# PSUM banks dealt out anew in an attention stage, and compressed exponentials in one operation

**Profile.** How to read it: one execution, slowest core, us unless ns; L and a number is a source line. 1 busy time by engine, 2 the same in 40 slices (tenths; PEclk the granted TensorE clock), 3 DMA queues, 4 the chain that set the end, 5 groups by cost and what they waited for, 6 DMA issues and landing times. The chain is left out here.

```text
span 2615.7 us, 32778 instructions; the slowest of 8 cores (2581.8 to 2615.7 us)
## 1 busy us (share of the span) xinstructions
PE 2043.5 (78%) x11820; PEld 1113.5 (43%) x11820; DVE 1407.8 (54%) x1584; ACT 891.4 (34%) x1343; POOL 214.0 (8%) x336
## 2 busy tenths in 40 slices
PE   0226564677767677579999999999999777799997
PEld 0124332565656562234444444444444323344443
DVE  3566186343434332317666767676767477745453
ACT  1247366565656542222333333323211144100000
POOL 0000000000000000000111011101000022211010
PEclk9967876898989898889999999999999899899998
DMA  5875686888787759948888888888654389766652
GB/s 154 265 233 174 128 201 167 186 178 178 173 175 171 175 127 293 279 182 290 290 297 293 284 294 289 296 292 297 224 192 169 119 307 330 265 202 205 217 174 79
DMA packets 113633, 578.24 MB, mean 221 GB/s; under 512 B 13378, under 2 KB 13634, under 8 KB 73154
## 3 DMA queue, kind: packets, MB, share of 16 engines
q0 software_dynamic: 45616, 231.76, 32.4%
q1 hardware_dynamic: 48274, 273.09, 31.8%
q10 hardware_dynamic: 19584, 71.31, 9.3%
HBM read 581.35 MB, written 50.33 MB: 241 GB/s over the span
## 5 line engine op out<-in xcount | busy, mean ns | idle before, releaser
L1318 PE MATMUL pg<-k1r,wgut 128*128 128x512 bf16 x2048 | 452.7, 379 | 0.0
L1318 PE MATMUL pu<-k1r,wgut 128*128 128x512 bf16 x2048 | 452.5, 379 | 0.0
L908 PE MATMUL pw<-wob,wg_b 128*128 128x256 bf16 x2048 | 273.7, 292 | 140.2 <-ACT wcb L1017 95.2
L1495 PE MATMUL pd<-k,wdt 128*128 128x512 bf16 x1536 | 336.2, 382 | 13.9 <-DVE hq L1569 8.1
L1318 PEld LDWEIGHTS pu<-k1r,wgut 128*128 128x128 bf16 x2048 | 200.5, 98 | 241.5
L1318 PEld LDWEIGHTS pg<-k1r,wgut 128*128 128x128 bf16 x2048 | 200.4, 98 | 241.6 <-issue 0.3
L908 PEld LDWEIGHTS pw<-wob,wg_b 128*128 128x128 bf16 x2048 | 205.0, 104 | 190.0 <-issue 156.3
L1334 ACT ACTIVATE gst<-hst 128x1024 f32<-128x1024 f32 x64 | 67.6, 1057 | 577.8 <-DVE hst L1390 577.8
L1495 PEld LDWEIGHTS pd<-k,wdt 128*128 128x128 bf16 x1536 | 151.1, 98 | 199.1 <-issue 20.9
L205 DVE TENSOR_REDUCE ppcol<-ppv 128x1 f32<-128x1024 f32 x128 | 151.9, 1213 | 130.4 <-DMA ppv<-wgu 130.2
L220 ACT ACTIVATE pp_dump<-ppa 128x1024 bf16<-128x1024 f32 x128 | 135.5, 1058 | 147.0 <-DMA ppa<-wgu 141.8
(11 more groups left out here) (205 smaller groups left out, 2176.8 us busy)
## 6 DMA issues: line engine op xcount, KB each, us to landing
wguf<-wgu SPq DMA_DIRECT2D x128, 1024.0 KB, 7.4
ppa<-wgu ACTq DMA_DIRECT2D x128, 512.0 KB, 7.6
ppv<-wgu SPq DMA_DIRECT2D x128, 512.0 KB, 8.8
wds<-wd POOLq DMA_DIRECT2D x64, 1024.0 KB, 9.4
wdf<-wd SPq DMA_DIRECT2D x64, 1024.0 KB, 8.8
wob<-wo POOLq DMA_DIRECT2D x32, 1024.0 KB, 11.9
h_spill<-hst POOLq DMA_DIRECT2D x64, 512.0 KB, 4.7
hq<-h_spill POOLq DMA_DIRECT2D x64, 512.0 KB, 6.7
```

The lines of the kernel that those rows point to most:

```text
L908: mm = t.matmul(pw[:, 0:256], wg_b[ft][:, 128 * i:128 * (i + 1)], wo_b[un % 2][:, 256 * i:256 * (i + 1)], start=i == 0, stop=i == 15)
L1318: mm = t.matmul(heads(bank[:, 512 * th:512 * (th + 1)], 4), wgu_t[k % NWT][:, 128 * c:128 * (c + 1)], k1r4[:, 4 * th:4 * (th + 1), c, :], ...
L1495: mm = t.matmul(pd[cc % 4][:, 512 * th:512 * (th + 1)], wd_t[k % NDT][:, 128 * fl:128 * (fl + 1)], k2[f][:, 512 * th:512 * (th + 1)], star ...
```

**Old kernel.**

- median of 3 runs: 2608.08 us (2607.03 to 2615.2)
- the profiled execution's own time: 2617.25 us
- its span on the slowest core (core 7): 2615.7 us
- spans of the 8 cores: 2581.8 to 2615.7 us
- PE / DVE / ACT busy, whole span: 2043.5 / 1407.8 / 891.4 us
- mean granted TensorE clock of the cores: 0.922 to 0.929

**Task.**

```python
c_scores = jnp.einsum('bhtd,bnd->bhtn', q, ck) * scale
c_out = attend(c_scores, valid[None, None], sink, ck, 'bhtn,bnd->bhtd')
sw_scores = jnp.einsum('bhtd,bsd->bhts', q, k_sw) * scale
sw_scores = CAP * jnp.tanh(sw_scores / CAP)
sw_out = attend(sw_scores, sw_mask[None, None], sink, v_sw, 'bhts,bsd->bhtd')
ao = (c_out + sw_out).transpose(0, 2, 1, 3).reshape(b, t, G, H // G * D)
inter = jnp.einsum('btgf,gfi->btgi', ao, Wg)
return inter.reshape(b, t, G * INTER) @ Wo
...
x = x + attn(xn, ...) + ffn(xn, w_gate_up, w_down)
```

**Modification.** The weighted sums `po` had two banks of PSUM and the weight product `pw` one; now `po` has one and `pw` two, used in turn. So each of the three parts of the weighted sums waits until VectorE has read the part before, and a product waits only for the copy of the last but one. TensorE's parts of a head are put in another order. The compressed exponentials were eight ScalarE operations a head, each with its own bias and a sum at the end; now VectorE subtracts the maximum from the whole tile (PSUM to SBUF), ScalarE takes one exponential of it in SBUF, and VectorE sums the rows. ScalarE's and VectorE's parts are put in another order as well.

```diff
-    cs_c = _sb(ph6, nc, "cs_c", [128, 8 * H])
+    cs_c = _sb(ph6, nc, "cs_c", [128, 8])
...
-    po = ps4.enter_context(nc.psum_tensor("po", [128, 2 * 512], F32))
-    pw = ps4.enter_context(nc.psum_tensor("pw", [128, 512], F32))
+    po = ps4.enter_context(nc.psum_tensor("po", [128, 512], F32))
+    pw = [ps4.enter_context(nc.psum_tensor(f"pw{i}", [128, 512], F32)) for i in range(2)]
...
-    OB = [(0, 3, 0), (3, 3, 1), (6, 2, 0)]
+    OB = [(0, 3), (3, 3), (6, 2)]
...
             def weighted(h, k):
...
-                if k == 2:
-                    t.wait_ge(s_sw, 3 * h + 1)
-                elif h:
-                    t.wait_ge(s_sw, 3 * h)
+                if h or k:
+                    t.wait_ge(s_sw, 3 * h + k)
...
             def product(k):
...
-                if k:
-                    t.wait_ge(s_we, k)
+                if k >= 2:
+                    t.wait_ge(s_we, k - 1)
                 for i in range(16):
-                    mm = t.matmul(pw[:, 0:256],
+                    mm = t.matmul(pw[k % 2][:, 0:256],
...
                 if h:
                     product(k + 1)
                     weighted(h - 1, 0)
-                    weighted(h - 1, 1)
+                    product(k + 2)
                 t.wait_ge(s_th, 5 * h + 1)
                 scores(h, 1, psS[1])
                 if h:
-                    product(k + 2)
+                    weighted(h - 1, 1)
+                    product(k + 3)
+                t.wait_ge(s_ec, h + 1)
+                scores(h, 2, psS[0])
+                if h:
                     weighted(h - 1, 2)
-                t.wait_ge(s_cexp, h + 1)
-                scores(h, 2, psS[0])
-                if h:
-                    product(k + 3)
+                    product(k + 4)
                     t.wait_ge(s_th, 5 * h + 2)
                     weighted_c(h - 1, psS[1])
...
                 turn(p_c, s_ptc)
                 if h:
-                    product(k + 4)
+                    product(k + 5)
                 t.wait_ge(s_th, 5 * h + 3)
                 scores(h, 3, psS[0])
                 if h:
-                    product(k + 5)
+                    product(k + 6)
                     turn_out(h - 1)
-                    product(k + 6)
                     t.wait_ge(s_cb, h)
...
             def compressed(h):
                 p = h % 2
-                a.wait_ge(s_nmc, h + 1)
-                if h:
-                    a.wait_ge(s_pc, h)
+                a.wait_ge(s_ec, h + 1)
                 a.activation(es_c[p][:], nm_c[p][:], AF.Exp, bias=sinkrep[:, h:h + 1])
-                for j in range(QT):
-                    mm = a.activation(e_c[:, 128 * j:128 * (j + 1)],
-                                      psS[0][:, 128 * j:128 * (j + 1)], AF.Exp,
-                                      bias=nm_c[p][:, j:j + 1],
-                                      accum_out=cs_c[:, 8 * h + j:8 * h + j + 1])
-                mm.then_inc(s_cexp, 1)
+                a.activation(e_c[:], e_c[:], AF.Exp).then_inc(s_cexp, 1)
...
                 window(h, 0)
+                if h:
+                    product(k + 1)
                 compressed(h)
+                if h:
+                    product(k + 2)
+                window(h, 1)
                 pp_sum_a(a, tiles.pop(0))
                 if h:
-                    product(k + 1)
-                window(h, 1)
-                if h:
-                    product(k + 2)
+                    product(k + 3)
                 window(h, 2)
                 if h:
-                    product(k + 3)
                     product(k + 4)
+                pp_sum_a(a, tiles.pop(0))
+                if h:
+                    product(k + 5)
                 window(h, 3)
                 pp_sum_a(a, tiles.pop(0))
                 if h:
-                    product(k + 5)
                     product(k + 6)
                 window(h, 4)
-                pp_sum_a(a, tiles.pop(0))
                 if h:
                     product(k + 7)
...
             def normalise_c(h):
                 v.wait_ge(s_cexp, h + 1)
-                av.inc(v.tensor_tensor(d_c[:], cs_c[:, 8 * h:8 * (h + 1)], es_c[h % 2][:],
-                                       op=ALU.add))
+                av.inc(v.reduce_sum(cs_c[:], heads(e_c[:], 8), axis=AX.X))
+                v.wait_ge(s_av, av.n)
+                av.inc(v.tensor_tensor(d_c[:], cs_c[:], es_c[h % 2][:], op=ALU.add))
...
                 v.tensor_scalar(nm_c[p][:], mx_c[:], sinkrep[:, h:h + 1], -1.0,
                                 ALU.max, ALU.mult).then_inc(s_nmc, 1)
+                v.wait_ge(s_nmc, h + 1)
+                v.tensor_tensor(heads(e_c[:], 8), heads(psS[0][:], 8),
+                                nm_c[p][:].unsqueeze(2).broadcast_to([128, 8, 128]),
+                                op=ALU.add).then_inc(s_ec, 1)
                 mask(h, 0, s_m0)
+                if h:
+                    scale_sw(h - 1, 0)
                 normalise_c(h)
                 if h:
-                    for k in range(3):
-                        scale_sw(h - 1, k)
+                    scale_sw(h - 1, 1)
+                    scale_sw(h - 1, 2)
                     combine(h - 1)
                 evict_c(h)
```

More of the change, by code:

```diff
@@ L832, in _program @@
                                      sem("s_cb"))
-    s_av = sem("s_av")
-    OB = [(0, 3, 0), (3, 3, 1), (6, 2, 0)]
+    s_av, s_ec = sem("s_av"), sem("s_ec")
+    OB = [(0, 3), (3, 3), (6, 2)]
     with nc.Block() as block:
@@ L879, in weighted @@
             def weighted(h, k):
-                j0, nj, b = OB[k]
+                j0, nj = OB[k]
                 if k == 0:
@@ L891, in weighted @@
                     for i in range(5):
-                        mm = t.matmul(po[:, 512 * b + NVA * jj:512 * b + NVA * (jj + 1)],
+                        mm = t.matmul(po[:, NVA * jj:NVA * (jj + 1)],
                                       p_sw[h % 2][:, 1024 * i + 128 * j:
@@ L949, in _ @@
                 if h:
-                    product(k + 2)
-                    weighted(h - 1, 2)
-                t.wait_ge(s_cexp, h + 1)
+                    weighted(h - 1, 1)
+                    product(k + 3)
+                t.wait_ge(s_ec, h + 1)
                 scores(h, 2, psS[0])
                 if h:
-                    product(k + 3)
+                    weighted(h - 1, 2)
+                    product(k + 4)
                     t.wait_ge(s_th, 5 * h + 2)
@@ L1016, in product @@
                 a.wait_ge(s_wm, k + 1)
-                a.copy(wcb[4 * gr + ft][:, 256 * ch:256 * (ch + 1)], pw[:, 0:256]
+                a.copy(wcb[4 * gr + ft][:, 256 * ch:256 * (ch + 1)], pw[k % 2][:, 0:256]
                        ).then_inc(s_we, 1)
@@ L1069, in scale_sw @@
             def scale_sw(h, k):
-                j0, nj, b = OB[k]
+                j0, nj = OB[k]
                 v.wait_ge(s_pv, 3 * h + k + 1)
-                c0 = 512 * b + 128
                 av.inc(v.tensor_scalar(
-                    d_sw[:, j0:j0 + nj], po[:, c0:c0 + NVA * (nj - 1) + 1:NVA],
+                    d_sw[:, j0:j0 + nj], po[:, 128:128 + NVA * (nj - 1) + 1:NVA],
                     esink[:, h:h + 1], None, ALU.add))
@@ L1078, in scale_sw @@
                 v.wait_ge(s_av, av.n)
-                src = po[:, 512 * b:512 * b + NVA * nj].rearrange(
+                src = po[:, 0:NVA * nj].rearrange(
                     "p (j d) -> p j d", j=nj)[:, :, 0:128]
@@ L1106, in mask @@
                                 op=ALU.mult).then_inc(done, 1)
-            av.inc(v.memset(cs_c[:], 0.0))
             for h in range(H):
```

**Estimate beforehand.** Transfers were taken to bound the attention stage: 406 us of DMA time at an estimated share of 0.88 gives 461 us, 59 us less than about 520, other stages unchanged; hence 2549 us, range 2512 to 2588 us.

**Effect.** The kernel now needs 2.7% less time.

The changed kernel is faster: ratio 0.9729 (95% interval 0.9671 to 0.9787), which on the 2611.4 us of the kernel before, timed beside it, is about 2541 us, 71 us less. Its plain median of four, 2641.2 us, holds two executions in which one die ran at a granted clock of 0.81 to 0.86 and which the ratio leaves out; the other two took 2537.1 and 2549.1 us.

What follows compares the result with a forecast made beforehand.

Steps and rivals of the forecast that it cites:

- The time and the limit: Attention stage: transfers, 406 us of DMA time, hold the stage to 461 us, 59 us less; time 2549 us.
- The waits for weight loads: Attention stage: DMA waits should grow from 45 us, since a weight buffer is reloaded only when its product is done.
- The share of 0.88: Attention stage: estimated DMA share after the change, up from 0.78, giving 406 / 0.88 = 461 us.
- the stages around it: Before and after the attention stage: they have their own work and should stay as they were.
- The second bank: Weight product: TensorE runs one product ahead, taking away most of its 95.2 us wait for ScalarE's copies.
- The way to the other side: Weighted sums in one bank wait for VectorE, about 6 us a head: 96 us lost, about 2645 us; chance of slower 0.06.
- The exponentials: Compressed exponentials on ScalarE: 41.9 + 25.4 us shrink to about 17, some 50 us less, part from the copies' path.
- the two added operations: VectorE in the attention stage: a subtraction and a sum a head, 39 us in all; busy 197.1 of 520 us, so room.

**Why the prediction was right.**

The main cause of the gain is that TensorE no longer waits for ScalarE's copies out of a single product bank: 97.7 us a core before, 13.8 after. It took the second bank and the new orders together. The two together, with the old exponentials, took 67 of the 71 us (ratio 0.9742 against 0.9729 for the whole change). The banks alone took 14 us and the orders alone about 31 (17 to 44).

**The time and the limit: right.** The forecast was 2549 us, from a stage that the transfers would stop at a DMA share of 0.88 and 461 us. Measured were some 2541 us, a share of 0.90, and 451 us on the profiled core. The waits for weight loads were to grow from 45 us and grew to 60.9. The share of 0.88 was an estimate with no row behind it, so that the stage came within 10 us of it is in part luck. That the transfers are what is left was shown by cutting the bytes of the loads that compete with the weights: it took 56 us off the changed kernel and 37 off the old one, and the wait for copies of the old one stayed at 95.4 us. That they hold the gain down shows too: with the bytes cut in both kernels the change is worth 90 us (0.9859 to 0.9514) in place of 71. That the stages around it would stay held as well (1636.4 and 1635.9 us behind the stage).

**The second bank: right as a mechanism, not as a cause by itself.** The forecast gave the bank "most of the 95.2 us". With nothing else changed it does take that wait away, to 0.2 us a core, and still the kernel was only 14 us faster: the bank came from the weighted sums, and their second part then waited 5 us a head for VectorE, 79.5 us in all on the slowest core. On top of the new orders the same bank is worth about 37 us, with either form of the exponentials. The rule that independent matmul groups should rotate through banks, so that one's eviction overlaps the next's matmuls, stands in the Trainium skill, Perfetto Trace Analysis, section Optimizing Tensor Performance. The waits for copies agree with it; the time agrees only where the bank that is given up is not waited for in turn.

**The way to the other side was real, and the orders are what closed it.** The forecast named the weighted sums in one bank, waiting behind the normalisation and ScalarE's exponential, at 6 us a head. With the banks alone it came at 5.3 us a head, and in one place: all 15 waits are of one part a head for VectorE's first scaling, which in the old order stands behind the normalisation too. The forecast put only the second and third scaling there, as the new order does. In the changed kernel VectorE scales the first part ahead of the normalisation, and TensorE has a product and scores to do between the parts; the wait is 8.8 us in all. Which of these two moves does more was not tried.

**The exponentials: the failed step.** The forecast had "some 50 us of ScalarE time go, part of it from the path of the copies"; its time did not rest on this, since the sum went by the transfers alone. ScalarE's busy time in the stage fell by 28.8 us, from 294.9 to 266.1. The term was mis-sized because the 41.9 us of exponentials and the 25.4 us of accumulator reads were added, and these overlap: in the timeline one exponential starts 0.34 us after the last, although one takes 0.35 us and its read 0.19 more, so the eight take 2.9 us a head and not 4.5. And of the path nothing was left: with banks and orders new, the new exponentials are worth 4 us, within the intervals, and with the bytes cut they are worth nothing (0.9514 with them, 0.9499 without). Alone in the old kernel the exponentials take 32 us and the orders about 31, and both together, without the second bank, only 34. So orders and exponentials replace each other. A reason that fits is that in the old order the copy of the second product stands behind the compressed exponentials on ScalarE and in the new one ahead of them; another is that the new exponentials give TensorE the score bank back after VectorE's subtraction. Neither step was tried by itself, so the cause stays open.

VectorE had room for the two added operations, as forecast: its busy time rose by 34.9 us (197.1 to 232.0), near the 39 us estimated.

**What to carry to other kernels.**

When a bank is moved from one user to another, read who will wait for the bank that was given up, and move that reader's work forward in its engine's order in the same step: here the bank alone gave 14 us, the orders alone about 31, and the bank with the orders 67. Where several parts of a change aim at one wait, their gains don't add (32 and 31 us alone, 34 together): try them apart before keeping an added operation. Before adding the rows of two operations of one engine, look at their starts in the timeline, since their records can overlap.

**What the runs showed of the hardware.**

A wait can be paid for twice. The timeline of TensorE in the changed kernel shows a product of 16 matmuls after a wait of 2.90 us for a weight load:

```profile
529.84 0.74 PE L890 MATMUL po<-vaug,p_sw 128*128 128x129 bf16 x10 [0.77 <-DVE o_sw L1074]
533.48 3.57 PE L906 MATMUL pw<-wob,wg_b 128*128 128x256 bf16 x16 [2.90 <-DMA wob<-wo]
536.84 1.06 PE L926 MATMUL psS<-ckv,p_cT 128*128 128x128 bf16 x8
...
538.55 2.10 PE L906 MATMUL pw<-wob,wg_b 128*128 128x256 bf16 x16
...
540.94 1.91 PE L906 MATMUL pw<-wob,wg_b 128*128 128x256 bf16 x16
...
599.10 2.38 PE L906 MATMUL pw<-wob,wg_b 128*128 128x256 bf16 x16 [3.54 <-DMA wob<-wo]
```

It takes 3.57 us, where 16 such matmuls take 1.91 in the line at 540.94 us. The windows of the same kernel say why: after the wait the granted clock is 0.50, the lower level of 1.2 GHz, and some microseconds of matmuls later it is 1.00.

```profile
533.50:537.00 3.50, 3.50 (x18) 2.44 (x19) 0.00 (x0) 0.00 (x0) 0.00 (x0) 0.50 1.07 263
...
540.00:546.00 6.00, 6.00 (x70) 5.35 (x68) 2.60 (x3) 4.57 (x7) 0.00 (x0) 1.00 0.32 104
```

That DMA waits between batches of matmuls halve the clock of the next batch is told in the Trainium skill, TensorE: Matmul & The Clock Gate, section HAM oscillation — how this bites in real kernels; the 0.50 after the wait agrees. The length of the wait alone does not say what it costs: after the one of 3.54 us the product took 2.38 us. In the last 2.4 us of the shorter wait the clock had already fallen to a mean of 0.73; in the longer one it was still 1.00, and it came down to 0.79 in the product and 0.67 in the 3.8 us of matmuls behind it.

What this costs over the stage the runs do not separate. In the changed kernel TensorE was busy 364.8 us at a mean clock of 0.90, and with the bytes cut 339.1 us at 0.97 for nearly the same number of matmuls. But before the change it was busy 380.1 us at 0.92, so the mean clock does not order the busy times by itself.
